# Query/key stage of a convolutional attention kernel: partial sums of two channel tiles begun a step early in buffers of their own

## The diff under test

The first tap of tiles 1 and 2 now goes into `begun`, a buffer of its own for each tile, which ScalarE starts within the step before; products are made and added to it in halves, with a semaphore for each half. Tile 1 has three products by DMA instead of two (five VectorE operations instead of six), TensorE makes three taps of tile 0 instead of four (six VectorE operations instead of five). The first VectorE operation on tiles 1 and 2 reads `begun` and writes `acc`. The gram is summed in PSUM over all steps, without the addition on VectorE at each step, and the transposes have three PSUM buffers instead of two. ScalarE's order of work is another one: squares and products lie between the evictions of the tap sums.

```diff
--- before.py
+++ after.py
@@ -268,14 +268,15 @@
     return [(j, tap, max((m for m in range(n) if ops[m][0] == j), default=None)) for n, (j, tap) in enumerate(ops)]
 
 
-QK_PE_TAPS = ALL_TAPS[:4]
-QK_DMA_TAPS = {1: ALL_TAPS[1:3], 2: ALL_TAPS[1:3]}
+QK_PE_TAPS = ALL_TAPS[:3]
+QK_DMA_TAPS = {1: ALL_TAPS[1:4], 2: ALL_TAPS[1:3]}
 
 
 def qk_dve_order():
 
     mine = {0: ALL_TAPS[len(QK_PE_TAPS):], 1: ALL_TAPS[1 + len(QK_DMA_TAPS[1]):], 2: ALL_TAPS[1 + len(QK_DMA_TAPS[2]):]}
-    ops = [(0, tap) for tap in mine[0]] + [(j, tap) for pair in zip(mine[1], mine[2]) for j, tap in zip((1, 2), pair)]
+    tiles = [0] * len(mine[0]) + [2, 1] * len(mine[1]) + [2] * (len(mine[2]) - len(mine[1]))
+    ops = [(j, mine[j][tiles[:n].count(j)]) for n, j in enumerate(tiles)]
     return [(j, tap, max((m for m in range(n) if ops[m][0] == j), default=None)) for n, (j, tap) in enumerate(ops)]
 
 
@@ -283,9 +284,12 @@
 
     HPX = NPX // 2
     JOBS = 6
+    NT = 3
     order = qk_dve_order()
     NDW = len(order)
-    NADD = 2
+    NADD = {j: len(taps) for j, taps in QK_DMA_TAPS.items()}
+    HR = R // 2
+    first_use = {j: min(n for n, op in enumerate(order) if op[0] == j) for j in (1, 2)}
     p = f"qk{b}_"
     s_row0, s_diag = sem(p + "row0"), sem(p + "diag")
     s_load = [sem(f"{p}load{s}") for s in range(2)]
@@ -293,24 +297,25 @@
     s_top, s_bottom = sem(p + "top_row"), sem(p + "bottom_row")
     s_edge = [sem(f"{p}edge_rows{s}") for s in range(2)]
     s_tap, s_tev, s_acc = sem(p + "taps_ready"), sem(p + "taps_evicted"), sem(p + "acc_started")
-    s_prod = sem(p + "products")
-    s_added = {j: sem(f"{p}products_added{j}") for j in (1, 2)}
+    s_prod = {(j, h): sem(f"{p}products{j}{h}") for j in (1, 2) for h in range(2)}
+    s_added = {(j, h): sem(f"{p}products_added{j}{h}") for j in (1, 2) for h in range(2)}
     s_dw = sem(p + "dw_ops")
     s_t, s_qkt = sem(p + "transposed"), sem(p + "transposed_evicted")
-    s_gram, s_gadd, s_sq = sem(p + "gram_tile"), sem(p + "gram_added"), sem(p + "squared")
+    s_gram, s_gcopy, s_sq = sem(p + "gram_tile"), sem(p + "gram_copied"), sem(p + "squared")
     with ExitStack() as ctx:
         row0_hi = sb(ctx, "row0_hi", [128, W])
         row0_lo = sb(ctx, "row0_lo", [LO, W])
         x_hi = [sb(ctx, f"x_hi{s}", [128, NPX]) for s in range(2)]
         x_lo = [sb(ctx, f"x_lo{s}", [128, HPX]) for s in range(2)]
-        prod = {j: sb(ctx, f"prod{j}", [128, NPX]) for j in (1, 2)}
+        begun = {j: sb(ctx, f"begun{j}", [128, NPX]) for j in (1, 2)}
+        prod = {(j, h): sb(ctx, f"prod{j}{h}", [128, HPX]) for j in (1, 2) for h in range(2)}
         diag = sb(ctx, "diag", [128, len(QK_PE_TAPS), 128])
         qk_t = [sb(ctx, f"qk_t{s}", [128, 384]) for s in range(4)]
         junk = sb(ctx, "junk", [128, NPX], BF16)
         y_ps = pb(ctx, "y_ps", [128, 2, PSUM_BANK])
         tap_ps = [pb(ctx, f"tap_ps{s}", [128, PSUM_BANK]) for s in range(2)]
-        t_ps = [pb(ctx, f"t_ps{s}", [128, PSUM_BANK]) for s in range(2)]
-        gram_ps = [pb(ctx, f"gram_ps{s}", [128, PSUM_BANK]) for s in range(2)]
+        t_ps = [pb(ctx, f"t_ps{s}", [128, PSUM_BANK]) for s in range(NT)]
+        gram_ps = pb(ctx, "gram_ps", [128, PSUM_BANK])
         tiles_after = [range(u * PT // JOBS, (u + 1) * PT // JOBS) for u in range(JOBS)]
 
         def shifted(c, j, tap, r0, rows):
@@ -353,18 +358,19 @@
                 for j in range(3):
                     nc.gpsimd.memset(y[0][j][:, 0, :], 0.0).then_inc(s_top, 1)
                 for c in range(NCH):
-                    for i in range(NADD):
-                        for j in (1, 2):
-                            if i == 0:
-                                pool.wait_ge(s_acc, 2 * c + j)
-                            pool.wait_ge(s_prod, 2 * NADD * c + 2 * i + j)
-                            pool.dma_start(acc[c % 2][j][:, :], prod[j][:, :], accum_op=ALU.add).then_inc(s_added[j], 16)
+                    for j, i in ((1, 0), (1, 1), (2, 0), (1, 2), (2, 1)):
+                        if i == 0:
+                            pool.wait_ge(s_acc, 2 * c + j)
+                        for h in range(2):
+                            pool.wait_ge(s_prod[j, h], NADD[j] * c + i + 1)
+                            pool.dma_start(begun[j][:, h * HPX:(h + 1) * HPX], prod[j, h][:, :], accum_op=ALU.add).then_inc(s_added[j, h], 16)
 
                 pool.wait_ge(s_yev, 3 + JOBS * NCH)
                 for j in range(3):
                     nc.gpsimd.memset(y[1][j][:, R + 1, :], 0.0).then_inc(s_bottom, 1)
                 for j in (1, 2):
-                    pool.wait_ge(s_added[j], 16 * NADD * NCH)
+                    for h in range(2):
+                        pool.wait_ge(s_added[j, h], 16 * NADD[j] * NCH)
 
             @block.tensor
             def _(pe):
@@ -387,18 +393,19 @@
                     ins.then_inc(s_y, 1)
 
                 def transpose_tile(c, t):
-                    if PT * c + t >= 2:
-                        pe.wait_ge(s_qkt, PT * c + t - 1)
+                    n = PT * c + t
+                    if n >= NT:
+                        pe.wait_ge(s_qkt, n - NT + 1)
                     for j in range(3):
-                        ins = nc.tensor.transpose(t_ps[t % 2][:, 128 * j:128 * j + 128], acc[c % 2][j][:, 128 * t:128 * t + 128], ident)
+                        ins = nc.tensor.transpose(t_ps[n % NT][:, 128 * j:128 * j + 128], acc[c % 2][j][:, 128 * t:128 * t + 128], ident)
                     ins.then_inc(s_t, 1)
 
                 def gram_tile(c, t):
                     pe.wait_ge(s_qkt, PT * c + t + 1)
                     for hp in range(2):
-                        ins = nc.tensor.matmul(gram_ps[c % 2][0:KC, KC * hp:KC * hp + KC], qk_t[t % 4][:, KC * hp:KC * hp + KC],
-                                               qk_t[t % 4][:, C + KC * hp:C + KC * hp + KC], start=(t == 0 and hp == 0),
-                                               stop=(t == PT - 1 and hp == 1), skip_group_check=True)
+                        ins = nc.tensor.matmul(gram_ps[0:KC, KC * hp:KC * hp + KC], qk_t[t % 4][:, KC * hp:KC * hp + KC],
+                                               qk_t[t % 4][:, C + KC * hp:C + KC * hp + KC], start=(c == 0 and t == 0 and hp == 0),
+                                               stop=(c == NCH - 1 and t == PT - 1 and hp == 1), skip_group_check=True)
                     ins.then_inc(s_gram, 1)
 
                 def taps(c):
@@ -434,8 +441,6 @@
                         if prev:
                             if u == 0:
                                 pe.wait_ge(s_dw, NDW * c)
-                                if c > 2:
-                                    pe.wait_ge(s_gadd, c - 1)
                             for t in tiles_after[u]:
                                 transpose_tile(c - 1, t)
                                 if t >= 2:
@@ -459,81 +464,81 @@
                     act.wait_ge(s_t, PT * c + t + 1)
                     if PT * c + t >= 4:
                         act.wait_ge(s_gram, PT * c + t - 3)
-                    nc.scalar.activation(qk_t[t % 4][:, :], t_ps[t % 2][:, 0:384], ACT.Copy).then_inc(s_qkt, 1)
-
-                def start_acc(c, j):
-                    nc.scalar.activation(acc[c % 2][j][:, :].rearrange("p (r w) -> p r w", w=W), shifted(c, j, ALL_TAPS[0], 0, R),
+                    nc.scalar.activation(qk_t[t % 4][:, :], t_ps[(PT * c + t) % NT][:, 0:384], ACT.Copy).then_inc(s_qkt, 1)
+
+                def start(c, j):
+                    if c > 0:
+                        act.wait_ge(s_dw, NDW * (c - 1) + first_use[j] + 1)
+                    if j == 1:
+                        if c > 0:
+                            act.wait_ge(s_edge[c % 2], 48 * ((c + 1) // 2))
+                        else:
+                            act.wait_ge(s_top, 3)
+                    act.wait_ge(s_yev, 3 + JOBS * c + 2 * j + 2)
+                    nc.scalar.activation(begun[j][:, :].rearrange("p (r w) -> p r w", w=W), shifted(c, j, ALL_TAPS[0], 0, R),
                                          ACT.Identity, scale=weight(j, ALL_TAPS[0]), bias=v128[:, j, VEC_BDW:VEC_BDW + 1]).then_inc(s_acc, 1)
 
                 def evict_taps(c, q):
                     act.wait_ge(s_tap, UNITS * c + q + 1)
+                    if q == 0 and c >= 2:
+                        act.wait_ge(s_sq, 3 * (c - 2) + 1)
                     nc.scalar.activation(acc[c % 2][0][:, q * 512:(q + 1) * 512], tap_ps[q % 2][:, :], ACT.Identity,
                                          bias=v128[:, 0, VEC_BDW:VEC_BDW + 1]).then_inc(s_tev, 1)
 
-                def product(c, i, j):
-                    before = NADD * c + i
-                    if before > 0:
-                        act.wait_ge(s_added[j], 16 * before)
+                def products(c, j, i):
                     tap = QK_DMA_TAPS[j][i]
-                    nc.scalar.activation(prod[j][:, :].rearrange("p (r w) -> p r w", w=W), shifted(c, j, tap, 0, R), ACT.Copy,
```

(81 more changed lines are left out.)

## What the kernel has to compute

```python
qkv = conv1x1(x, w_qkv) + b_qkv
qkv = conv3x3_depthwise(qkv, w_dw) + b_dw           # nine taps, each channel by itself
q, k, v = split(qkv, 3, axis=-1)
q = q / max(norm(q over all pixels), 1e-12)          # k the same
attn = softmax(einsum('bhcn,bhdn->bhcd', q, k) * temperature)   # "gram" over all pixels n
```

## Baseline

| what | value |
| --- | --- |
| time, median of 3 runs | 7094.68 us (7093.87 to 7098.57) |
| the profiled execution | 7096.59 us, span 7094.8 us |
| mean granted TensorE clock | 0.97 of full speed |
| busy in the span: TensorE, VectorE, ScalarE | 6168.1, 5761.3, 4025.2 us |
| query/key multiply-adds on VectorE | first at 338.0 us, last at 3589.9 us |
| `acc<-prod` DMA, 1024 KB each | 256 of them, 8.8 us from issue to landing (median) |
| ScalarE eviction of a transposed tile (L462) | 1024 of them, mean 488 ns |

### One profiled run, no edit

The page is one execution under the profiler, slowest core; times in us unless marked ns, Lnnn a source line. Parts: engine busy times, 40 slices in busy tenths (PEclk is TensorE's granted clock), DMA queues, the critical chain, the costliest instruction groups (busy, mean ns, idle before and its releaser), DMA issues. The chain is left out here.

```text
span 7094.8 us, 69046 instructions
## 1 busy us (share of the span) xinstructions
PE 6168.1 (87%) x27814; PEld 3177.5 (45%) x27814; DVE 5761.3 (81%) x4623; ACT 4025.2 (57%) x4279; POOL 348.2 (5%) x671
## 2 busy tenths in 40 slices
PE   0388888889679888898869999999995999979998
PEld 0245555555445555555534444444442444434444
DVE  8577878777758787777769999999995888867776
ACT  0166666666546666666636665666665777722221
POOL 0000000000000000000000000000000111100000
PEclk9999999999899999999989999999997999989999
DMA  9556555565355655656524555545545999979997
GB/s 414 216 117 148 120 141 138 123 146 120 84 129 121 141 128 132 142 121 146 114 95 160 178 170 185 171 168 180 176 160 151 242 259 260 253 282 391 384 382 320
DMA packets 765807, 1331.54 MB, mean 188 GB/s; under 512 B 21328, under 2 KB 612144, under 8 KB 693808
## 3 DMA queue, kind: packets, MB, share of 16 engines
q1 hardware_dynamic: 728624, 1058.69, 43.9%
q0 software_dynamic: 36864, 268.45, 18.6%
HBM read 707.49 MB, written 301.99 MB: 142 GB/s over the span
## 5 line engine op out<-in xcount | busy, mean ns | idle before, releaser
L550 DVE SCALAR_TENSOR_TENSOR acc<-y,v,acc 128x2048 f32<-128x2048 f32 x1088 | 2495.4, 2347 | 764.3 <-DMA acc<-prod 629.7
L927 DVE SCALAR_TENSOR_TENSOR acc<-y,v,acc 128x2048 f32<-128x2048 f32 x672 | 1530.8, 2347 | 32.1 <-ACT acc L839 32.1
L455 ACT ACTIVATE y<-y_ps,bias_y 128x1024 f32<-128x1024 f32 x384 | 428.6, 1116 | 844.4 <-PE y_ps L385 725.8
L414 PE MATMUL tap_ps<-y,diag 128*128 128x512 f32 x2048 | 891.6, 593 | 0.0
L393 PE MATMUL t_ps<-ident,acc 128*128 128x128 f32 x3072 | 534.0, 287 | 390.2 <-ACT qk_t L462 258.2
L379 PE MATMUL y_ps<-x_hi,wq_hi 128*128 128x512 f32 x1536 | 784.5, 636 | 46.5 <-ACT y L455 45.1
L414 PEld LDWEIGHTS tap_ps<-y,diag 128*128 128x128 f32 x2048 | 382.3, 189 | 462.4 <-issue 462.4
L393 PEld LDWEIGHTS t_ps<-ident,acc 128*128 128x128 f32 x3072 | 331.6, 142 | 556.3 <-ACT qk_t L462 314.6
L462 ACT ACTIVATE qk_t<-t_ps 128x384 f32<-128x384 f32 x1024 | 458.2, 488 | 136.7 <-PE t_ps L393 75.4
L1254 ACT ACTIVATE w_x<-w_x,u_add,u_mul 128x2048 f32<-128x2048 f32 x96 | 192.4, 2084 | 591.9 <-DMA w_x<-x_d 591.9
L1062 ACT ACTIVATE h_u<-h_x,u_add,u_mul 128x1024 f32<-128x1024 f32 x192 | 417.7, 2241 | 183.8 <-DVE h_h L1156 162.3
(11 more groups left out here) (193 smaller groups left out, 7749.3 us busy)
## 6 DMA issues: line engine op xcount, KB each, us to landing
acc<-prod POOLq DMA_DIRECT2D x256, 1024.0 KB, 8.8
x_half<-xc SPq DMA_DIRECT2D x64, 1536.0 KB, 10.3
res<-xc SPq DMA_DIRECT2D x64, 1536.0 KB, 10.2
x_d<-xb SPq DMA_DIRECT2D x96, 1024.0 KB, 8.5
h_x<-x_d SPq DMA_DIRECT2D x96, 1024.0 KB, 9.1
part_d<-h_x SPq DMA_DIRECT2D x96, 1024.0 KB, 8.5
w_x<-x_d SPq DMA_DIRECT2D x48, 2048.0 KB, 17.0
w_p<-part_d SPq DMA_DIRECT2D x48, 2048.0 KB, 13.0
```

Source lines behind the costliest of these rows:

```text
L414: ins = nc.tensor.matmul(tap_ps[q % 2][:, :], diag[:, n, :], shifted(c, 0, tap, q * UR, UR), start=(n == 0), stop=(n == len(QK_PE_TAPS) - 1))
L455: nc.scalar.activation(at, y_ps[:, :, :].rearrange("p h (r w) -> p h r w", w=W), ACT.Identity, bias=bias_y[:, j, b:b + 1]).then_inc(s_yev, 1)
L550: nc.vector.scalar_tensor_tensor(a, shifted(c, j, tap, 0, R), weight(j, tap), a, ALU.mult, ALU.add).then_inc(s_dw, 1)
L927: nc.vector.scalar_tensor_tensor(a, y[s][j][:, dy:dy + R, dx:dx + W], v128[:, 3 if j < 2 else 4, tap:tap + 1], a, ALU.mult, ALU.add).then_ ...
```

## Measured

The kernel now needs 4.3% more time.

The changed kernel takes 7398.37 us (median of 4 runs, 7396.77 to 7403.71), against 7095.22 us before: 1.0428 times as long, 95% interval 1.041 to 1.0446, or 303 us more. The forecast, 7150 us within 7070 to 7215, had the right direction and was far too small.

What follows compares the result with a forecast made beforehand. A loop of VectorE, ScalarE, TensorE and the adding DMA bounds the stage: 1.2 us more per step over 62 steps is +74 us, some 10 us back per image, so +55 us: 7150 us, within 7070 to 7215.

Steps and rivals of the forecast that it cites:

- VectorE's 17 operations and the DMA wait: VectorE's step: 17 multiply-adds take 39.9 us of 49.6; its idle time for DMA sums, 629.7 us in all, goes.
- ScalarE's and TensorE's loop: Per step, ScalarE's work for the next step must end before VectorE starts it: 50.8 us, 1.2 more than before.
- the laid-out loop: One step's schedule: fourth projection evicted at 15.9 us, sixth at 29.6, three evictions by 36.8, close at about 50.5.
- the last step of each image: At each image's end: free of DMA waits, this step gives back some 10 us per image.
- the start of tile 1: ScalarE's start in the old buffer waits until VectorE's eighth operation has read it, at 18.8 us; a 3 us wait.
- a fifth product: ScalarE's work per step: one more product for the DMA sums, 1.99 us a step.
- The other side: ScalarE meets neither the buffer wait nor TensorE's late taps: loop about 48 us, kernel 7000 us; faster by over 0.2%, chance 0.25.

## Review

### Why the prediction had the direction and missed the size

**The main cause.** The change puts ScalarE's starts and products for the next step between evictions that TensorE waits for. TensorE stands still for 3.9 and 5.9 us in each step of 54.6 us, and its granted clock falls to 1.2 GHz for much of the work behind each wait (0.57 of full speed granted over the 6.1 us behind the first). With the two waits filled by matmuls whose results nobody reads, and nothing else changed, the kernel took 7177.2 us instead of 7398.4: 221 of the 303 us lost are the clock, which in that kernel is granted in full. This agrees with the Trainium skill, "TensorE: Matmul & The Clock Gate", section "HAM oscillation — how this bites in real kernels", which describes a kernel whose waits between tiles put the array back to the low clock every time. There the waits are for DMA; here they are for ScalarE.

**That VectorE's 17 operations and the DMA wait would no longer set the step: right.** No operation inside a step waits any more; VectorE's whole wait, 15.4 us a step, is for the last eviction of tap sums, 1062.8 us in all.

**That ScalarE's and TensorE's loop would set it, at 50.5 us and 50.8 with semaphores: right in its form, and almost exact at full clock.** With both waits filled the step is 50.9 us: the sixth projection is evicted 29.2 us into the loop (29.6 had been reckoned), the three evictions behind it end at 36.5 us (36.8), and the rest takes 13.6 us (13.7).

**The step that failed: all of TensorE's durations in the laid-out loop were taken from stretches at full clock.** The sum had the sixth projection evicted 29.6 us into the loop, which starts with the eviction of the first; it was 31.3 us (2684.39 less 2653.11). Three evictions were to end at 36.8 and ended at 38.5 us. From there to the last tap eviction 13.7 us were reckoned, 15.4 us measured, since the taps began at 1.2 GHz: the twelve gram matmuls and the first 18 tap matmuls took 11.1 us together, and 9.3 us in the kernel with filled waits. Twice 1.7 us, with 0.7 us of waiting for the next projection where 0.3 us had been allowed, are the 3.8 us from 50.8 to 54.6. The waits themselves were in the sum; what they do to the clock was not, though the trace of the kernel before already had 0.69 granted in a stretch where four projection matmuls took 3.25 instead of 1.91 us.

**That the last step of each image would give back some 10 us: mis-sized, and the other end was left out.** From the first operation of an image's last step to the end of its gram it is 52.1 us after and 55.8 and 56.4 us before, 4 us less. Ahead of the first operation each image takes 11 and 13 us more, which the sum did not have. So even at full clock the forecast of 55 us more would have been low: with both waits filled the kernel is 82 us slower than before, 59 of them in the 62 steps.

**That the start of tile 1 would wait about 3 us for VectorE's eighth operation: right, 2.94 us, and worth more than it is long.** With tile 1's first operation moved to the front of VectorE's step the kernel took 7130.7 us, 268 us less than the changed one: 4.3 us a step, the wait and, by subtraction, some 1.4 us of clock. With this and the second of TensorE's waits filled it took 6996.3 us, 99 us faster than before the change. The idea of the change, sums begun a step early, therefore gains once the buffer comes free early and the clock is kept up; without the filled wait it is still 36 us slower than before. Unread matmuls in the kernel before the change, whose granted clock in this stage was 0.97, were not tried, so some of the 99 us may be theirs.

**That a fifth product was affordable: borne out as far as tested, not isolated.** With the old split (four taps on TensorE, four products) the kernel took 7304.4 us, 94 us less than the changed one, but VectorE then frees the buffer an operation earlier. Against the kernel with tile 1's first operation at the front, which has the new split and no buffer wait either, it was 2.5 us a step slower. That speaks against the amount of the fifth product as the cause of the loss; the two kernels differ in VectorE's order too.

**What the order of ScalarE's work is worth.** With the transposed tiles evicted before the starts and products the kernel took 7201.2 us, 197 us less. It did not go below the time before: the start still waits 2.95 us for its buffer, TensorE then waits 4.38 us and once more, between its taps, 3.05 us for ScalarE, and is slow behind both. How much of the rest each of these costs was not tested.

**The other side.** The forecast named 7000 us for a loop without the buffer's wait and without TensorE's late taps. 6996.3 us were measured without the first of them, with the clock kept up behind the second wait. So the way to it was right in its first half; that the numbers agree within 4 us owes something to chance, since the second half was another. Not tried: a second `begun` buffer for tile 1.

### What to carry to other kernels

Work that is moved ahead to free one engine lands in another engine's ordered row: look at what stands behind it there, and who waits for that. When a laid-out schedule contains waits of several microseconds on TensorE, price what follows them at the low clock too (behind 3.9 us of waiting, transposes took 0.85 instead of 0.49 us), or give TensorE something to do; here that was 3.7 us of 54.6. And a buffer that is reused a step later should be read first, not last: moving one operation to the front was worth 268 us.

### What the runs showed of the hardware

- Unread work can shorten a kernel. Thirteen unread matmuls a step, 8.7 us of TensorE, took 221 us off the time, because the clock stayed at 2.4 GHz behind the waits.
- In the changed kernels a wait of 1.11 us left the transposes behind it at 0.49 us; waits of 3.94 us were followed by transposes of 0.85 us. The same twelve gram matmuls took 2.24 us after an idle wait of 5.92 us and 1.33 us after a filled one. In the kernel before, of two waits of 2.01 us in one step the first was followed by a slow projection group (3.25 us) and the second by a fast one (1.91 us).
- Halving the accumulating transfers did not halve their time: 512 KB took 7.7 us from issue to landing (median of 640), 1024 KB had taken 8.8 us (median of 256). The halves are issued in pairs, about 1 us apart, so that both are on their way at once; that this is the reason was not tested. In the other kernels with the same halves the median was 6.1 to 7.8 us.
- ScalarE's product in halves took 2.17 us for the pair against 1.99 us for the whole: 0.18 us for one more instruction.
